# A recommendation tower on one core: two id loads issued earlier, and the pairwise products of each tile cut into halves around the second and third layers

## The edit

SyncE loads the ids of the second pair (pair 1) at other places of its list: those of the pair's first tile ahead of the load of the one-hot table number 7, and those of its second tile ahead of the loads of `w2s` and `w3s`. The ids of later pairs are loaded as before. On TensorE, the products of a tile are cut in halves of 128 matmuls. In each step of the loop, layer 2 is cut by its two output blocks, and the order becomes: half the first tile's products, half of layer 2, the other half of the products, the other half of layer 2, half the second tile's products, layer 3, the other half of them. The products' signal is sent after the second half. The first pair, outside the loop, keeps whole products.

```diff
+            def load_next_ids(p, s):
+                for g in range(TG):
+                    sp.wait_ge(s_rows[s][g], gathered(p, g))
+                load_ids(p + 1, s)
...
             sp.dma_start(b2s[:, :], b2).then_inc(s_wts, 16)
+            load_next_ids(0, 0)
             load_table(NOH0)
             sp.wait_ge(s_g, 1)
             load_table(NOH0 + 1)
             load_table(NOH0 + 2)
+            load_next_ids(0, 1)
             sp.wait_ge(s_g, 2)
             sp.dma_start(w2s[:, :, :], w2.rearrange("(c p) n -> p c n", p=P)).then_inc(s_wts, 16)
             sp.dma_start(w3s[:, :], w3).then_inc(s_wts, 16)
-            def step(p):
+            with sp.Fori(1, NPAIR - 1) as p:
                 for s in range(2):
-                    for g in range(TG):
-                        sp.wait_ge(s_rows[s][g], gathered(p, g))
-                    load_ids(p + 1, s)
-            step(0)
-            with sp.Fori(1, NPAIR - 1) as p:
-                step(p)
+                    load_next_ids(p, s)
...
-            def gram_products(p, s):
+            def gram_products(p, s, half=None):
+                if half != 1:
+                    gram_waits(p, s)
-                for g in range(GS):
+                for g in range(GS) if half is None else range(half * GS // 2, (half + 1) * GS // 2):
                     for q in range(4):
...
-                ins.then_inc(s_g, 1)
+                if half != 0:
+                    ins.then_inc(s_g, 1)
...
-            def layer2(p):
-                pe.wait_ge(s_mf, p * 3 + 2)
-                for c in range(H2 // P):
-                    for k in range(H1 // P):
+            def layer2(p, c):
+                if c == 0:
+                    pe.wait_ge(s_mf, p * 3 + 2)
+                for k in range(H1 // P):
...
-                gram_products(p, 0)
-                layer2(p - 1)
-                gram_products(p, 1)
+                gram_products(p, 0, 0)
+                layer2(p - 1, 0)
+                gram_products(p, 0, 1)
+                layer2(p - 1, 1)
+                gram_products(p, 1, 0)
                 layer3(p - 1)
+                gram_products(p, 1, 1)
```

More of the change, by code:

```diff
@@ L508, in transpose_rows, with gram_waits @@
                 ins.then_inc(s_t, 1)
-            def gram_products(p, s):
+            def gram_products(p, s, half=None):
+                if half != 1:
+                    gram_waits(p, s)
+                for g in range(GS) if half is None else range(half * GS // 2, (half + 1) * GS // 2):
+                    for q in range(4):
+                        at = (GS * q + g) * NF
+                        ins = pe.matmul(gb[GP * q:GP * q + GP, GP * g:GP * g + NF], emb[s][:, at:at + GP],
+                                        emb[s][:, at:at + NF], start=True, stop=True)
+                if half != 0:
+                    ins.then_inc(s_g, 1)
+            def gram_waits(p, s):
                 pe.wait_ge(s_tf, group(p, s, TG))
@@ L540, in layer1 @@
                 ins.then_inc(s_m, 1)
-            def layer2(p):
-                pe.wait_ge(s_mf, p * 3 + 2)
-                for c in range(H2 // P):
-                    for k in range(H1 // P):
-                        ins = pe.matmul(mb[0][:, c * PAIR:(c + 1) * PAIR], w2s[:, k, c * P:c * P + P], h1[:, k, :],
-                                        start=(k == 0), stop=(k == H1 // P - 1))
-                ins.then_inc(s_m, 1)
+            def layer2(p, c):
+                if c == 0:
+                    pe.wait_ge(s_mf, p * 3 + 2)
+                for k in range(H1 // P):
+                    ins = pe.matmul(mb[0][:, c * PAIR:(c + 1) * PAIR], w2s[:, k, c * P:c * P + P], h1[:, k, :],
+                                    start=(k == 0), stop=(k == H1 // P - 1))
+                if c == H2 // P - 1:
+                    ins.then_inc(s_m, 1)
             def layer3(p):
```

## The computation

```python
e = jnp.stack([tbl_0[ids[:, 0]], ..., tbl_26[ids[:, 26]]], axis=1)   # (2048, 27, 128)
z = einsum('bnd,bmd->bnm', e, e)[:, i, j]                            # i, j = triu_indices(27, k=1)
h = jnp.concatenate([z.reshape(2048, -1), dense_ctx], axis=1)        # 351 + 16 columns
h = jnp.maximum(h @ W_top1 + b_top1, 0.0)                            # 512
h = jnp.maximum(h @ W_top2 + b_top2, 0.0)                            # 256
y = h @ W_top3                                                       # 1
```

## The kernel as it stood

| what | value |
|---|---|
| time, median of 3 runs | 420.14 us (419.72 to 420.23) |
| time of the profiled execution | 421.39 us |
| its span in the profile | 419.6 us |
| TensorE (PE) busy | 349.1 us, 83% |
| GpSimd (POOL) busy | 271.1 us, 65%; 278 gathers, mean 972 ns |
| VectorE (DVE) busy | 258.4 us, 62% |
| ScalarE (ACT) busy | 171.5 us, 41% |
| load of `w2s`, issue to landing | 7.8 us |
| load of `w3s`, issue to landing | 8.3 us |
| chain that ended last | PE 69%, POOL 15%, issue 9%, DMA 4% |

### One profiled run, no edit

One profiled execution on the slowest core, in us unless ns is written; L12 is line 12 of the kernel. 1 busy time (PEld: TensorE's weight loads), 2 busy tenths in 40 slices (PEclk: granted clock), 3 DMA queues, 4 the chain that ended last, 5 costly groups with the idle time before them and its releaser, 6 DMA issues.

```text
span 419.6 us, 14835 instructions
## 1 busy us (share of the span) xinstructions
PE 349.1 (83%) x6194; PEld 324.9 (77%) x6194; DVE 258.4 (62%) x751; ACT 171.5 (41%) x244; POOL 271.1 (65%) x286
## 2 busy tenths in 40 slices
PE   0567723078977899999999999899999999999997
PEld 0556613077976899889997999799978998899986
DVE  2799564036862387729791879378845885497121
ACT  1266143034531165407450646244524653265422
POOL 6777750377777777777777777777777777770000
PEclk9996876569989699999999999999999999999999
DMA  6659451222342232323242314233312332230000
GB/s 148 174 150 237 85 161 25 76 57 54 61 81 53 61 83 56 83 50 87 54 83 54 87 50 85 54 57 80 86 50 58 83 78 61 53 81 12 1 2 1
DMA packets 26995, 30.92 MB, mean 74 GB/s; under 512 B 10417, under 2 KB 20913, under 8 KB 26978
## 3 DMA queue, kind: packets, MB, share of 16 engines
q0 software_dynamic: 8896, 18.24, 16.7%
q10 hardware_dynamic: 12576, 5.22, 8.0%
q1 hardware_dynamic: 5506, 7.23, 6.6%
HBM read 30.61 MB, written 0.05 MB: 73 GB/s over the span
## 4 chain that ended last, share of the span: by engine, by line
PE 69%; POOL 15%; issue 9%; DMA 4%; ACT 2%; SPq 0%; POOLq 0%; DVE 0%
PE xb L499 32%; POOL rows L239 15%; PE gb L519 12%; PE mb L538 7%; PE mb L546 6%; PE tb L507 6%; DMA idx<-ids 2%; DMA rows<-tbl,idx 2%; PE mb L554 2%; ACT emb L341 1%; PE mb L530 1%; PE xb L606 1%; PE mb L630 0%; PE tb L606 0%; PE gb L606 0%
## 5 line engine op out<-in xcount | busy, mean ns | idle before, releaser
L239 POOL DMA_INDIRECT rows<-tbl,idx x278 | 270.3, 972 | 106.2 <-issue 103.1
L281 DVE TENSOR_SCALAR onehot<-idb,rown 125x256 fp32r<-125x256 uint16 x674 | 208.0, 383 | 56.8 <-PE xb L499 45.4
L499 PE MATMUL xb<-onehot,tab 125*128 125x256 f32 x1348 | 191.3, 298 | 19.4 <-DVE onehot L281 19.4
L499 PEld LDWEIGHTS xb<-onehot,tab 125*128 125x128 f32 x1348 | 176.3, 201 | 21.0 <-issue 20.0
L349 ACT ACTIVATE emb<-tb 128x384 f32<-128x384 f32 (+1 forms) x80 | 89.1, 1114 | 40.9 <-PE tb L507 40.4
L341 ACT ACTIVATE emb<-xb 128x256 f32<-128x256 f32 x77 | 53.2, 691 | 65.4 <-PE xb L499 65.4
L507 PE MATMUL tb<-ident,rows 128*128 128x128 f32 x278 | 47.2, 290 | 31.7 <-DMA rows<-tbl,idx 31.5
L519 PE MATMUL gb<-emb 128*32 128x27 f32 x4096 | 55.5, 198 | 15.9 <-ACT emb L341 5.2
L519 PEld LDWEIGHTS gb<-emb 128*32 128x32 f32 x4096 | 46.5, 111 | 27.8 <-issue 25.5
L290 DVE STREAM_TRANSPOSE zrow<-gb 128x864 f32<-128x864 f32 x16 | 17.3, 1082 | 77.3 <-PE gb L519 73.0
L507 PEld LDWEIGHTS tb<-ident,rows 128*128 128x128 f32 x278 | 34.8, 150 | 34.7 <-issue 21.8
(11 more groups left out here) (42 smaller groups left out, 73.4 us busy)
## 6 DMA issues: line engine op xcount, KB each, us to landing
idb<-ids_u ACTq DMA_DIRECT2D x14, 320.0 KB
rows<-tbl,idx POOLq DMA_INDIRECT x278, 2.6
raw<-tbl SPq DMA_DIRECT2D x6, 448.0 KB
raw<-tbl SPq DMA_DIRECT2D x4, 560.0 KB
w1s<-w SPq DMA_DIRECT2D x1, 512.0 KB, 5.8
w2s<-w SPq DMA_DIRECT2D x1, 512.0 KB, 7.8
raw<-tbl SPq DMA_DIRECT2D x6, 52.0 KB
raw<-tbl SPq DMA_DIRECT2D x4, 65.0 KB
```

The source lines that it names most:

```text
L239: pool.indirect_dma_start(out=rows[s][:, FG * g + j, :], out_offset=None, in_=tables[f][:, :], in_offset=bass.IndirectOffsetOnAxis(ap=idx[ ...
L281: ins = dve.tensor_scalar(onehot[slot][:, i, :], idb[0:KR, f, :], rown[:, tcol[KT[f]] + t:tcol[KT[f]] + t + 1], None, ALU.is_equal)
L499: ins = pe.matmul(bank[:, 0:PAIR], tab[f][:, part, t, :], onehot[slot][:, i, :], start=(t == 0 and part == 0), stop=(t == KT[f] - 1 and pa ...
```

## Expected

TensorE was taken to set the pace in steady steps (42.57 us busy of 43.90). From 420.1 us, 18 for the early ids and 3.5 for the halves were subtracted, giving 398.6, rounded to 398, range 390 to 403.

## Timing with the edit

The edit saved 3.7% of the run time.

The changed kernel takes 404.26 us (median; 403.25 to 405.02) beside 419.93 us before: a ratio of 0.9634, 95% interval 0.9599 to 0.967. It is 15.7 us faster, and lies 1.3 us above the top of the range forecast.

A forecast was written before the change was run, and what follows sets the result against it.

The forecast's parts named there:

- the 21.5 forecast: Whole kernel: the predicted gain, 18 us from the early ids and 3.5 us from the halves.
- The loop starts at about 78.4: TensorE's loop start: after waiting for w3s, 8.3 us to landing, it begins at about 78.4 instead of 86.2 us.
- It should need a steady 43.90 plus about 1.6: Step 1, no longer held by gathers: 43.90 us instead of 56.00, plus about 1.6 while the clock recovers.
- 0.5 us a step, 3.5 in seven steps: Halves in the loop: layer 2 hides a few product pauses, less switching costs, winning 0.5 us a step, 3.5 in seven.
- the slowest rival: Halves' starts stall 1.3 us each, layer 2's pauses add, early gathers delay w2s: some 424 us; chance of slower 0.02.
- the forecast 18: Loop start and step 1: early ids let step 1 end at 124 instead of 142.2 us, 18 us kept to the end.

## Review

### Why the prediction was right in direction and too low by 6 us

**Main cause.** The gain is the early load of one tile's ids. Before, SyncE issued the ids of the second pair at 70.78 us, behind two weight loads that wait for the first pair's products, and GpSimd stood still for 20.19 us; after, the ids of that pair's first tile were issued at 35.83 us and GpSimd never waits for over 0.31 us there. With the early ids alone, without the halves, the kernel took 404.42 us, with the whole change 404.26, before 420 us. With the halves alone it took 417.47. With the halves and only the first tile's ids early it took 404.9, so that of the two loads this one suffices.

**What held, and the gain that GpSimd could not pass on.** The prediction said that GpSimd would go straight on, that TensorE would still win less than 20 us at the loop's start because it waits for w3s there, and that step 1 (the loop's first pass, over the second pair) would no longer be held by gathers. So it came: GpSimd ends its gathers 19.9 us earlier (357.3 for 377.2 us), the loop starts 5.6 us earlier, and TensorE idles 9.69 us up to the landing of w3s. With w2s and w3s waited for only ahead of layer 2, the loop started at 70.54 us and not at 80.63, and the time fell to 399.91 us. That shows that the wait held the loop. It also shows that the wait hid another: of the 10.1 us only 4.35 were won, as a gather beside the loads of the one-hot ids and of w2s landed late (7.24 us after issue) and the granted clock fell once more (0.57 from 78 to 82 us, after TensorE had idled 3.88 us for those rows).

**Where it failed.** Three steps, all terms of the sum. In the profiles 16.4 us were won (419.6 to 403.2), 5.1 less than the 21.5 forecast.

1. "The loop starts at about 78.4": it started at 80.63. The last products of the first pair end 1.3 us later (70.94, not 69.62), which holds back the issue of w3s, and w3s lands 8.89 us after it and not 8.3. I took both from one execution and gave them no room. Cost: 2.2 us. That the early gathers cause this is not shown: with the ids late again and no gathers beside these products, w2s, which is issued behind them, went out at 71.20 us, later than here (70.98); and w3s landed after 7.6 us, beside gathers, in the kernel that waits for it later. With the same wait for w3s the loop started at 79.03 us in the kernel with whole products and at 81.23 in the one with only the first tile's ids early, so part of the 2.2 us is the spread of single executions.
2. "It should need a steady 43.90 plus about 1.6" for step 1: it took 47.1 (33.77 up to the products, 13.33 in them), 1.6 more. With the early ids alone it took 49.7, as its products then take 16.51 us. Only part of the excess in step 1 before, 56.00 for 43.90, was the wait for gathers: TensorE's own waits for them in this step made 4.1 us, in three places. Pauses inside its products and the clock after them were another part, and ids can't remove those. They stood in the chain before (1.35 us from 129.78, 1.28 from 138.37), and I put them down to the gathers.
3. "0.5 us a step, 3.5 in seven steps" for the halves. Steps 2 to 7 should have won 3.0 and won 1.3 (2.1 in steps 2 to 6, less 0.7 in step 7). Against the kernel with early ids and whole products, steps 2 to 6 take 219.24 for 219.47 us: 0.2 in five steps, not 2.5. The halves did remove pauses beside gathers (four halves 7.15 us in step 6, two wholes 8.01), but each return from layer 2 to products idles 0.33 us, and there are two of them in a step and not one. Step 2 also began at a lower clock than with whole products and early ids (its first 16 lookup matmuls took 2.83 us, not 2.17), but at a higher one than in the kernel before (3.49 us), so that part of the 2.1 us isn't the halves' work either. In step 7 no gather runs, nothing is to be hidden, and the cost remains: 41.33 for 40.60 us.

These are 2.2 + 1.6 + 1.7 = 5.5 us short. The 0.5 us that the halves should have won in step 1 makes it 6.0, of which 0.9 is rounding and bounds of steps set a little differently. The rest of the 6.3 us between 398 and 404.26 is nearly all rounding 398.6 down (0.6) and the profiled pair's larger difference (16.4 us, 15.7 by the medians).

The sum for the slowest rival is wrong as well, though the forecast does not use it: four new pauses of 1.3 us in each of seven steps are 36.4 us, which makes 456 us with nothing won at the start and 438 with the forecast 18 won, not some 424. No such pause shows in the products of steps 2 to 6.

**The halves did their work where it was not forecast.** In step 1's products they won 3.2 us (13.33 for 16.51), once. The four kernels with halves took 13.07 to 13.69 us there, the two with whole products 15.80 and 16.51. The long pauses there come with the loop's first pass: with early ids and whole products the DMA view from 113 to 117 us, around a pause of 1.94 us in TensorE's products, has a packet on the queue that fetches instructions (queue, packets, MB, share):

```profile
q8 instruction: 1, 0.02, 2.5%
```

After the change that queue moves nothing from 140 to 200 us, and no such pause shows in steps 2 to 6. The Trainium skill, "Runtime: NRT & Kernel Launch", section "Instruction fetch mechanics", says that engines stream their instructions in blocks of 16 KiB over a DMA queue of their own, mostly hidden; 0.20 MB in 12 packets agrees with the size, and the pauses of 1 to 1.9 us in runs of short matmuls may be where it isn't hidden here. That the packets cause the pauses is only argued from their times; no run took them away. In the kernel before, four packets start between 128 and 142 us, at 128.5, 132.2, 136.9 and 140.7. The first and the third end about where the two long pauses begin (129.78 and 138.37); the other two fall in layers 2 and 3, where no pause shows. With halves, two of the three packets in step 1's products (at 116.3 and 119.7 us) fall in layer 2, and one long pause is left, of 0.96 us. In the total the halves can't be told from nothing once the ids are early: 404.26 and 404.42 us overlap. With the ids late they give a ratio of 0.9948 (0.99 to 0.9996), a small gain at best.

### What to carry to other kernels

A small load that feeds another engine belongs ahead of the waits of the engine that issues it: here 13.5 KB of ids behind a wait cost some 15 us. Before adding up what a freed engine wins, list every other wait at the point where it joins the rest, and ask what each will be once the transfers run beside each other. A step that is long for one visible wait may be long for other causes too. Its length less that wait, and the steady length, are two bounds rather than forecasts: here 51.9 us (56.00 less 4.1) and 45.5 us (43.90 and 1.6 for the clock), where 49.7 came with the early ids alone and 47.1 with the halves too. And splitting a run of short matmuls pays only where it has pauses, since each switch costs again.

### What the runs showed of the hardware that was not expected

- Short matmuls slow down while GpSimd issues gathers: 256 products (128x32 weights, 27 columns) take 4.06 us beside gathers and 2.35 us without. The pauses of about 0.18 us come in the rhythm of the gathers, two in every 1.25 us; their cause was not tried.
- The load of w3s is 1 KB and landed 8.89 us after its issue, which came 0.43 us behind that of 512 KB of w2s, while 320 KB of one-hot ids were loaded too.
- TensorE's granted clock was 0.55 over an idle stretch of 9.69 us and 0.50 while the first 16 lookup matmuls after it ran, the lower of its two levels (1.2 and not 2.4 GHz): they took 3.76 us in place of 2.16. Where the loop started at 70.54 us, right behind the products and with no idle stretch, the granted clock was 1.00 and the same 16 took 2.15 us.
